# Rounds of a five-strand pipeline: one join for four rounds, and two layers in one pipeline

**Profiler page.** How to read it: one execution, slowest core, us unless ns; L and a number is a source line. 1 busy time by engine, 2 the same in 40 slices (tenths; PEclk the granted TensorE clock), 3 DMA queues, 4 the chain that set the end, 5 groups by cost and what they waited for, 6 DMA issues and landing times. The chain is left out here.

```text
span 30176.6 us, 241177 instructions
## 1 busy us (share of the span) xinstructions
PE 23481.3 (78%) x76374; PEld 11632.4 (39%) x76374; DVE 24695.1 (82%) x22640; ACT 14235.5 (47%) x18039; POOL 19917.7 (66%) x11077
## 2 busy tenths in 40 slices
PE   7888886878887888788778878787888766666666
PEld 3444443333333333333333333333333244434443
DVE  7888887989998999899899989998999755655565
ACT  5666664444444544444445444444444423322332
POOL 5677765777777777777777777777777623322332
PEclk9999998999999999999999999999999877777777
DMA  1000002555555555555555555555555411111111
GB/s 37 14 12 12 14 12 84 155 164 153 154 162 157 153 154 158 160 154 154 164 154 155 153 165 153 154 154 164 153 154 161 127 31 35 32 33 32 34 33 32
DMA packets 1138507, 3272.39 MB, mean 108 GB/s; under 512 B 165447, under 2 KB 179624, under 8 KB 1100581
## 3 DMA queue, kind: packets, MB, share of 16 engines
q1 hardware_dynamic: 1137444, 3259.83, 36.0%
HBM read 2918.80 MB, written 321.13 MB: 107 GB/s over the span
## 5 line engine op out<-in xcount | busy, mean ns | idle before, releaser
L54 POOL TENSOR_TENSOR b_hC<-b_hh,b_Cb 128x784 f32<-128x784 f32 x6144 | 11738.7, 1919 | 4218.0 <-DVE b_hh L1178 3634.8
L1178 DVE TENSOR_TENSOR_SCAN b_hh<-b_dA,PS 128x784 f32<-128x784 f32 x6144 | 10978.6, 1787 | 880.9 <-ACT b_dA L1154 56.9
L50 PE MATMUL PS<-b_hC,ident 128*128 128x512 f32 (+1 forms) x24576 | 9520.6, 510 | 774.7 <-POOL b_hC L54 766.9
L1154 ACT ACTIVATE b_dA<-b_dt,b_Ab 128x784 f32<-128x784 f32 x6144 | 5763.3, 945 | 6312.5 <-DVE b_hh L1178 6118.7
L54 DVE TENSOR_TENSOR PS<-b_dtx,PS 128x784 f32<-128x784 f32 x6144 | 5893.7, 959 | 606.8 <-PE PS L50 602.4
L50 PEld LDWEIGHTS PS<-b_hC,ident 128*128 128x128 f32 x24576 | 4319.8, 195 | 4917.3 <-issue 3142.6
L54 POOL TENSOR_TENSOR a_side_acc<-a_side_acc,a_side_tmp 128x784 f32<-128x784 f32 x1728 | 3234.1, 1877 | 1369.4 <-ACT a_side_tmp L466 1162.9
L50 PE MATMUL PS<-b_stk,b_one 96*128 96x512 bf16 (+1 forms) x8192 | 2162.2, 348 | 2229.0 <-DVE b_hh L1178 1955.8
L64 DVE SCALAR_TENSOR_TENSOR PS<-a_pad,a_ker,PS 128x784 f32<-128x784 f32 x3328 | 3459.4, 1039 | 158.8 <-PE PS L50 38.6
L50 PE MATMUL PS<-a_pad,a_dg 128*128 128x392 f32 x7424 | 2644.9, 513 | 246.9 <-ACT a_o L474 105.3
L50 PEld LDWEIGHTS PS<-b_stk,b_one 96*128 96x128 bf16 x8192 | 582.6, 100 | 4059.3 <-DVE b_hh L1178 3145.9
(11 more groups left out here) (231 smaller groups left out, 28712.5 us busy)
## 6 DMA issues: line engine op xcount, KB each, us to landing
b_Cb<-c_scratch SPq DMA_DIRECT2D x4096, 392.0 KB, 3.5
b_Cb<-c_scratch SPq DMA_DIRECT2D x4096, 196.0 KB, 3.5
x<-out SPq DMA_DIRECT2D x128, 588.0 KB, 4.9
xs_scratch<-b_tA SPq DMA_DIRECT2D x64, 1176.0 KB, 6.0
b_xv<-xs_scratch SPq DMA_DIRECT2D x64, 1176.0 KB, 9.7
y_scratch<-b_yb SPq DMA_DIRECT2D x192, 392.0 KB, 4.2
b_tA<-y_scratch SPq DMA_DIRECT2D x64, 1176.0 KB, 16.4
sz_scratch<-b_tC SPq DMA_DIRECT2D x32, 1176.0 KB, 8.1
```

Source lines behind the costliest of these rows:

```text
L50: return e.matmul(out, lhsT, rhs, start=start, stop=stop, skip_group_check=True)
L54: return e.tensor_tensor(out=out, in0=a, in1=b, op=op)
L1154: e.activation(dA[g % 3][:, :], dtb[g // 16 % 2][:, :], ACT.Exp, scale=Ab[:, o, c_:c_ + 1]).then_inc(S["s_dA"], 1)
L1178: e.tensor_tensor_scan(out=h, data0=a, data1=x, initial=0.0, op0=ALU.mult, op1=ALU.add).then_inc(S["s_scan"], 1)
```

**Starting point.**

| what | before |
|---|---|
| time, median of 3 runs | 30166.51 us |
| the profiled execution: time, span | 30178.42 us, 30176.6 us |
| mean granted TensorE clock, whole span | 0.908 of full speed |
| 25000 to 26000 us (full rounds of the first of the two layers): granted clock | 0.77 |
| the same 1000 us: busy PE, DVE, ACT, POOL | 689.0, 599.1, 320.0, 316.2 us |
| from 24298.6 us (first load of strand i) to the end of the span | 5878.0 us |

**Reference program.**

```python
# layers 2 and 3, t is (64, 784, 96)
t = t + attn(_ln_t(t)); t = t + ffn(_ln_t(t))

def attn(x):
    h = relu(bn1(x @ w1.T))                          # 96 -> 192
    X = fft(h, axis=1, norm='ortho')                 # over the 784 positions
    xr = relu(X.real * rd - X.imag * idg + rb)       # rd, idg: diagonals of r and i
    xi = relu(X.imag * rd + X.real * idg + ib)
    y = ifft(xr + 1j * xi, axis=1, norm='ortho').real
    return bn2(y @ w2.T)                             # 192 -> 96

def ffn(x):                                          # operands in float8 (5, 2), sums in float16
    h = relu(qlinear(x, W1, b1))                     # 96 -> 384
    return qlinear(h, W2, b2)                        # 384 -> 96
```

**Modification.** The last two layers become one pipeline of 64 pairs: the weights of both are loaded ahead, into tiles of their own, and strand g of the second layer follows that of the first without an emptying and a filling. Four rounds stand between joins. Within the four, semaphores are not cleared; each wait adds what the earlier rounds of the four have added (`was`), and where a buffer was protected by the join there is now a wait for the strand of the round before (`wait_past`). The feed-forward input x3 has two buffers. The order `turns` and the arithmetic are the same. The diff, cut to its core (most `e.wait_ge(S[...], v)` become `wait(e, at, ..., v)` in the same way):

```diff
+            w1s = [sb(f"w1_{l}", [97, DI]) for l in range(2)]; frs = [sb(f"fr_{l}", [FT, 4, 3 * 128]) for l in range(2)]
...
-            xb = sb("xb", [96, 2 * L]); lob = sb("lob", [96, 2 * L]); x3 = sb("x3", [96, 2 * L]); xn3 = sb("xn3", [96, 2 * L]); lnt3 = sb("lnt3", [96, 2 * L])
+            xb = sb("xb", [96, 2 * L]); lob = sb("lob", [96, 2 * L]); x3s = [sb(f"x3_{k}", [96, 2 * L]) for k in range(2)]; xn3 = sb("xn3", [96, 2 * L]); lnt3 = sb("lnt3", [96, 2 * L])
...
+        adds = dict(g_x=16, m_mm=8, m_v=11, m_a=12, m_p=2, d_mm=4, d_v=32, d_a=8, d_p=16, i_x=16, i_mm=5, i_v=17, i_a=5, i_p=3,
+                    i_st=32, f_x=16, f_mm=12, f_v=20, f_a=14, f_p=1, f_st=32)
+
+        def was(at, sem, back=0):
+            return adds[sem] * max(at["past"][sem[0]] - back, 0)
+
+        def wait(e, at, sem, v):
+            e.wait_ge(S[sem], was(at, sem) + v)
+
+        def wait_past(e, at, sem, back=0):
+            if was(at, sem, back):
+                e.wait_ge(S[sem], was(at, sem, back))
...
         def mix_pe(e, at):
-            yield from norm_pe(e, half2(x2), half2(lnt), 0, 2, "m_mm", 0, "m_v", 0, "m_a", 0)
+            w1 = w1s[at["layer"]["m"]]
+            wait_past(e, at, "g_x")
+            wait_past(e, at, "m_a")
+            yield from norm_pe(e, half2(x2), half2(lnt), 0, 2, *norm_counts(at, "m"))
...
         def mix_dve(e, at):
...
-                e.wait_ge(S["m_a"], 10 + 2 * q)
+                wait(e, at, "m_a", 10 + 2 * q)
+                wait_past(e, at, "m_p")
...
         def dft_pe(e, at):
+            wait_past(e, at, "m_v")
+            wait_past(e, at, "m_p")
+            wait_past(e, at, "d_v")
...
         def back_pe(e, at):
+            w2 = w2s[at["layer"]["i"]]
+            wait_past(e, at, "d_v")
+            wait_past(e, at, "i_a")
...
         def feed_pe(e, at):
-            e.wait_ge(S["f_x"], 16)
+            x3, fw1q, fw2q = x3s[at["slot"]], fw1qs[at["layer"]["f"]], fw2qs[at["layer"]["f"]]
+            wait_past(e, at, "f_a")
+            wait(e, at, "f_x", 16)
...
         def back_sp(e, at):
+            wait_past(e, at, "i_st")
             e.dma_start(two(xb[:, :]), outf[:, bass.ds(at["i"] * 2, 2), :]).then_inc(S["i_x"], 16)
...
         def feed_sp(e, at):
+            x3 = x3s[at["slot"]]
+            wait_past(e, at, "i_st")
+            wait_past(e, at, "f_st", 1)
             e.dma_start(two(x3[:, :]), outf[:, bass.ds(at["f"] * 2, 2), :]).then_inc(S["f_x"], 16)
...
+        R = 4
+        def four_rounds(e, name, first, at_pair):
+            past = dict.fromkeys(lag, 0)
+            for r in range(R):
+                at = dict(past=dict(past), slot=r % 2, layer={})
+                for k, v in lag.items():
+                    found = at_pair(first + r - v, r - v)
+                    if found is not None:
+                        at["layer"][k], at[k] = found
+                layer_round(e, name, at)
+                for k in lag:
+                    past[k] += k in at
             if name != "sp":
                 fence(e, name)
                 return
-            for k, sem, v in (("g", "g_x", 16), ("i", "i_x", 16), ("f", "f_x", 16), ("i", "i_st", 32), ("f", "f_st", 32)):
-                if k in at:
-                    e.wait_ge(S[sem], v)
+            for sem in ("g_x", "f_x", "i_x", "i_st", "f_st"):
+                if past[sem[0]]:
+                    e.wait_ge(S[sem], adds[sem] * past[sem[0]])
             fence_sp(e, used_c)
...
         def layers(e, name):
-            with e.Fori(0, 2 if only is None else only - 1) as layer:
+            n = 2 if only is None else only - 1
+            for layer in range(n):
                 weigh[name](e, layer)
-                for r in range(4):
-                    layer_round(e, name, {k: r - v for k, v in lag.items() if r >= v})
-                with e.Fori(0, PAIRS - 4) as i:
-                    layer_round(e, name, {k: i + (4 - v) for k, v in lag.items()})
-                for r in range(PAIRS, PAIRS + 4):
-                    layer_round(e, name, {k: r - v for k, v in lag.items() if r - v < PAIRS})
+            for layer in range(n):
+                four_rounds(e, name, layer * PAIRS, fixed)
+                with e.Fori(0, PAIRS // R - 1) as i:
+                    four_rounds(e, name, 0, lambda q, r: (layer, i * R + (R + r)))
+            four_rounds(e, name, n * PAIRS, fixed)
```

More of the change, by code:

```diff
@@ L1307, in build @@
             sb = new(ctx, "c_")
[L1308 to L1310 removed]
             Fc = sb("Fc", [FT, 2, 2, NF * FT]); Gi = sb("Gi", [FT, 2, NF, 2 * FT])
[L1312 to L1315, removed]
+            bnp = sb("bnp", [97, 4, DI]); bnb = sb("bnb", [97, DI]); b2 = sb("b2", [96, 4])
+            fw1 = sb("fw1", [96, 384]); fw2 = sb("fw2", [128, 3, C])
+            fb1 = sb("fb1", [128, 3]); fb1h = sb("fb1h", [128, 3], F8); fb2 = sb("fb2", [96, 1]); fb2h = sb("fb2h", [96, 1], F8)
+            w1s = [sb(f"w1_{l}", [97, DI]) for l in range(2)]; frs = [sb(f"fr_{l}", [FT, 4, 3 * 128]) for l in range(2)]
+            w2s = [sb(f"w2_{l}", [128, 2, C]) for l in range(2)]
+            inv2s = [sb(f"inv2_{l}", [96, 1]) for l in range(2)]; bia2s = [sb(f"bia2_{l}", [96, 1]) for l in range(2)]
+            fw1qs = [sb(f"fw1q_{l}", [96, 384], F8) for l in range(2)]; fw2qs = [sb(f"fw2q_{l}", [128, 3, C], F8) for l in range(2)]
+            fb1qs = [sb(f"fb1q_{l}", [128, 3]) for l in range(2)]; fb2qs = [sb(f"fb2q_{l}", [96, 1]) for l in range(2)]
             xw = sb("xw", [97, 2, 2, L + 1])
@@ L1332, in weights_sp @@
         def weights_sp(e, layer):
+            w1, fr_, w2 = w1s[layer], frs[layer], w2s[layer]
             for dst, name, p in ((bnp[:, :, :], "c_bn1", 97), (fr_[:, :, :], "c_fr", FT)):
@@ L1346, in weights_dve @@
         def weights_dve(e, layer):
+            w1, inv2, bia2 = w1s[layer], inv2s[layer], bia2s[layer]
+            fw1q, fw2q, fb1q, fb2q = fw1qs[layer], fw2qs[layer], fb1qs[layer], fb2qs[layer]
             e.wait_ge(S["w_cst"], 176)
@@ L1364, in weights_act @@
             fold_act(e, bnp[:, 3, :], "w_v", 0, "w_a")
-            fold_act(e, inv2[:, :], "w_v", 7, "w_a")
+            fold_act(e, inv2s[layer][:, :], "w_v", 7, "w_a")
             e.wait_ge(S["w_v"], 12)
@@ L1380, in build, with norm_counts, parts_of @@
         used_c = signals("g_x m_mm m_v m_a m_p d_mm d_v d_a d_p i_x i_mm i_v i_a i_p i_st f_x f_mm f_v f_a f_p f_st")
-        rd, idg, rb, ib = (fr_[:, q, :] for q in range(4))
+        adds = dict(g_x=16, m_mm=8, m_v=11, m_a=12, m_p=2, d_mm=4, d_v=32, d_a=8, d_p=16, i_x=16, i_mm=5, i_v=17, i_a=5, i_p=3,
[7 more added lines that the diff above has]
+                e.wait_ge(S[sem], was(at, sem, back))
+        def norm_counts(at, k):
+            return k + "_mm", was(at, k + "_mm"), k + "_v", was(at, k + "_v"), k + "_a", was(at, k + "_a")
+        def parts_of(at):
+            return (frs[at["layer"]["d"]][:, q, :] for q in range(4))
         mcols = [(0, 0, 0, 128), (128, 1, 0, 128), (256, 0, 128, 192), (320, 1, 128, 192)]
@@ L1394, in mix_pe @@
                     n = 2 * q + g0 // 2
-                    e.wait_ge(S["m_v"], 5)
-                    e.wait_ge(S["m_a"], 8 + n)
+                    wait(e, at, "m_v", 5)
+                    wait(e, at, "m_a", 8 + n)
                     for g in (g0, g0 + 1):
@@ L1404, in mix_act @@
         def mix_act(e, at):
-            yield from norm_act(e, half2(xn), half2(lnt), 0, 2, "m_mm", 0, "m_v", 0, "m_a", 0)
-            e.wait_ge(S["m_v"], 4)
+            yield from norm_act(e, half2(xn), half2(lnt), 0, 2, *norm_counts(at, "m"))
+            wait(e, at, "m_v", 4)
             e.activation(xw[0:96, 1, :, 1:L + 1], xn2[:, :, ::-1], ACT.Copy).then_inc(S["m_a"], 1)
@@ L1412, in mix_act @@
                 for g0 in (0, 2):
-                    e.wait_ge(S["m_mm"], 5 + 2 * q + g0 // 2)
+                    wait(e, at, "m_mm", 5 + 2 * q + g0 // 2)
                     e.activation(hs[:, q, g0:g0 + 2, :], PS[0:FT, 0:2, 0:384], ACT.Relu).then_inc(S["m_a"], 1)
@@ L1417, in mix_dve @@
         def mix_dve(e, at):
-            yield from norm_dve(e, half2(x2), half2(xn), half2(lnt), half2(xn), 0, 2, "m_mm", 0, "m_v", 0, "m_a", 0)
-            e.wait_ge(S["m_v"], 4)
+            yield from norm_dve(e, half2(x2), half2(xn), half2(lnt), half2(xn), 0, 2, *norm_counts(at, "m"))
+            wait(e, at, "m_v", 4)
             e.tensor_copy(xw[0:96, 0, :, 0:L], xn2).then_inc(S["m_v"], 1)
@@ L1427, in mix_dve @@
                 yield
-                e.wait_ge(S["m_v"], 7 + 3 * q)
+                wait(e, at, "m_v", 7 + 3 * q)
                 if "d" in at:
-                    e.wait_ge(S["d_mm"], 4)
+                    wait(e, at, "d_mm", 4)
                 tt(e, sd[:, q, 0, :, :], ab[:, q, :, 0, :], ab[:, q, :, 1, :], ALU.add).then_inc(S["m_v"], 1)
@@ L1445, in dft_pe @@
                 if f:
-                    e.wait_ge(S["d_v"], 8 * (f - 1) + 4)
+                    wait(e, at, "d_v", 8 * (f - 1) + 4)
                 for z_ in range(2):
```

(100 more changed lines are left out.)

8 lines of the change are left out of this document (6 added, 2 removed).

**Predicted.** No engine is full; a fixed-order chain across engines, with the join on it, bounds a round. Removing 51 joins (561 us) and merging the layers (107 us) sum to 668 us, so 29500 us, range 29330 to 29650.

**Outcome.** The kernel now needs 1.4% less time.

The changed kernel takes 29747.82 us (median of 3 runs, 29735.6 to 29761.77) against 30166.51 before: 419 us less, a ratio of 0.9861 (95% interval 0.9848 to 0.9875). The forecast was 29500 us, 29330 to 29650. The direction came, with 419 of the 668 us.

A forecast was written before the change was run, and what follows sets the result against it.

The forecast's parts named there:

- the 668 us: Whole kernel: predicted saving, 561 us from joins removed plus 107 us from the last two layers run as one pipeline.
- 11 us for each join removed: Boundaries between rounds of the last two layers: each of 51 joins taken away was to save 11 us.
- That a join's gap lies on the path, and that TensorE passes it at once when it is gone: Round boundaries: TensorE's 9.1 us idle and slow first inverse transform, together 11.9 us, bound the round and go without the join.
- That the 11 us stay saved: Rounds without a join: 11 us each counted in full over 51 boundaries; waits elsewhere were named only as a risk.
- a rise was named as what might bring more: TensorE's clock: idling less, it was granted the higher clock more of the time, so more gain might come; no size given.
- That the remaining joins cost what they cost before: The 16 of 67 boundaries that keep their join: the sum gave them no change in cost.
- That merging the layers saves 107 us: Last two layers as one pipeline: 5605 us instead of 5756, second weights' 44 us now ahead; 107 us saved.
- That the loads behind the old join are needed only some 15 us later, so that they are no wait: Round start: loads that follow the old round's stores are needed only some 15 us later, so TensorE can go straight on.
- The chance of slower, by a clock that falls to 0.5 with the joins gone: Full rounds: granted clock falls from 0.77 to 0.5, a round takes some 99 us, the kernel 30700 us; chance of slower 0.03.
- the 561 us forecast for them: Round boundaries of the last two layers: 51 joins removed at 11 us each, 561 us in all.

**Why the prediction was wrong.**

The main cause of the measured outcome, 419 us less: 51 of the 67 joins between rounds are gone. With them put back alone the kernel took 30073.6 us, 0.9977 of the time before, so they are worth 1.16%, some 350 us; the merging of the two layers, with its larger loop body, is the other 70. The step of the prediction that failed is the price of a join, "11 us for each join removed": it was worth 6.9. The time of a join was freed, but other products of TensorE then ran 4 us a round slower, at a lower clock.

- **That a join's gap lies on the path, and that TensorE passes it at once when it is gone:** right. Where no join is left, the first inverse-transform product follows the last feed-forward product without a wait. The forecast read its price off one join, with a gap of 9.1 us and a first product of 5.65 us instead of 2.85. In the mean the gap was 8.4 us, and the first product took 5.3 us behind a join and 3.2 without one, so some 10.5 us were freed: the 11 was near.
- **That the 11 us stay saved:** wrong, the main miss, 4.1 us for each of 51 joins, about 210 us. The sum had no term for the clock; a rise was named as what might bring more. The granted clock went from 0.77 to 0.75 in full rounds, though TensorE waited less: the two products with w2, late in the round, went from 8.2 to 10.2 us in the mean, and a round without a join took 82.2 us where 88.9 less 11 would be 78. Against the kernel with the joins put back, TensorE's products other than the inverse transforms took 54.3 us a round instead of 50.3, while its waits inside the round were no longer (18.0 us against 19.5): the time went into slower products and not into new waits. Two more runs bear this out. Products whose results nobody reads, put into three waits of TensorE, raised the clock to 0.87 and made the changed kernel 0.47% faster (29590 us). The same kernel with a join after each round gained nothing clear from them, as its products with w2 now ran slow in 28 of 55 rounds and without them in none; with the waits filled the 51 joins are worth 471 us, 9.2 each. And moving one load ahead removed a wait of TensorE that lay on the chain that ended last; in a round without a join the waits fell from 18.0 to 16.8 us, the busy time rose from 64.2 to 65.4, and the time of the kernel stayed (0.9863 against 0.9861).
- **That the remaining joins cost what they cost before:** wrong by 3.5 us at twelve of them. The loop body is four rounds long, and behind a jump back TensorE's first product came 3.5 us after SyncE's release, where it was 0.05 before; instructions were fetched in between, and none in the loop of the kernel before. With all rounds in line this wait was gone and a join took 8.4 us in the mean. In the rounds that end in a join the products with w2 also took 12.0 us, where they took 8.2 before.
- **That merging the layers saves 107 us:** right in kind. It measured 70 (some 40 to 100 by the interval) together with the jumps, which hold up TensorE for 42 us. With the 210 us above this makes up the miss of 248 us.
- **That the loads behind the old join are needed only some 15 us later, so that they are no wait:** wrong in 18 of 44 rounds without a join, where TensorE waited up to 1.8 us for the load of the feed-forward input; 0.5 us in the mean of all 44, an estimated 37 us over the kernel. In the round whose chain was read the load took 6.5 us to land. With the load moved ahead this wait was gone and the time no shorter.
- **The chance of slower, by a clock that falls to 0.5 with the joins gone:** the mechanism was named, but priced as all or nothing. It came in part: the mean clock of full rounds fell only to 0.75, and the joins gave about 210 us less than the 561 us forecast for them, more than a third.

With the loops written out, the waits filled and the load moved together, the kernel took 29500 us, the time that was forecast for the change alone. That the two times agree is chance: the three edits are no part of the change, and the forecast did not count on them.

What stays open: why the clock came back before the products with w2 in most rounds with joins and in fewer than half without, though TensorE's work ahead of them in the round is the same; and the rest of a join between 9.2 us and the 11 of the forecast, which may be the waits that were not filled, the price of the added products themselves, or in part noise (9.2 stands for 8 to 10.4).

**What to carry to other kernels.**

Where an engine's clock depends on how it is used, the idle time taken from it is not yet time saved: price a removed wait with every product behind it at the lower clock too, and read the granted clock and the lengths of the same late products before and after. A wait on the chain that ended last can be worth little if the work behind it slows down when the wait goes, so test the wait by itself, and add it up over all rounds first. When a loop body grows by unrolling, price the jump back anew at the joins that stay.

**What the runs showed of the hardware.**

- TensorE's clock moved between its two levels (1.2 and 2.4 GHz; 5.65 and 2.85 us for the same inverse-transform product) several times in a round. It was low after the 8 to 9 us of a join and after the 5.6 us wait for the input of the products with w1. The Trainium skill, "TensorE: Matmul & The Clock Gate", section "What's actually happening", says that "the default state is throttled, and activity releases the throttle"; the trace agrees for these two waits. But work behind a wait did not always bring it back soon: in one round shown above the products from 25955.86 to 25984 us, with waits of 1.7 and 0.4 us between them, all ran at the low level (granted clock 0.50), and in a round of the kernel before, behind the same wait, it was back by 25511.1 us, within the first product with w2.
- More work made a kernel faster: 24 added products a round, with 870 instead of 757 busy us in 1000, and 0.47% less time.
- A jump back over four rounds held TensorE up for 3.5 us, over one round for nothing that shows. Between the release and TensorE's first product two queues began to fetch a packet of instructions each (0.02 and 0.01 MB); in the loop of one round none was fetched in 1900 us. The Trainium skill, "Runtime: NRT & Kernel Launch", section "Instruction fetch mechanics", says that a taken branch whose target lies outside the instruction pages held makes the engine wait for their fetch; the trace agrees with these packets, and the wait vanished with the loops (12.4 us at a join with a jump, 8.4 in the mean with all rounds in line).
